# A second buffer for the summed expert rows: folding the first half of a mixture's output into the kept images while the second half scatters

## The chip, the cores and the metric

One core of one Trainium2 chip runs the whole program. The metric is the device time of one execution in microseconds; lower is better. Times of the kernel before are from three runs and from one profiled execution.

## What is computed

The input is 16 images of 128 channels and 28 x 28 pixels. A convolution block (layer norm over channels, 3 x 3 depthwise, 1 x 1 pointwise, each with batch norm, relu and pruning) is added to the input. Its result, read as 12,544 tokens of 128 values, goes through a mixture of 8 experts, and that is added too:

```python
logits = x_flat @ Wr
probs = jax.nn.softmax(logits, axis=0)
vals, idx = jax.lax.top_k(probs.T, C)            # 1,024 tokens for each of 8 experts
selected = x_flat[idx]
h = gelu(einsum('ecd,edf->ecf', selected, W1) + b1)
out_e = einsum('ecf,efd->ecd', h, W2) + b2
output = zeros_like(x_flat).at[idx].add(vals[..., None] * out_e)
...
x = x + conv(_ln_c(x)); t = _to_tokens(x)
t = t + ffn(_ln_t(t)); x = _from_tokens(t, x)
```

A token may be picked by several experts, so rows of different experts can fall on the same row of the sum. Within one expert all tokens differ.

## The kernel before

The program is written by hand for five engines, each with its own list of instructions and semaphores between them; nothing reorders it. It has four stages: the convolution by image (up to about 215 us), a search for each expert's threshold (to about 260 us), the experts (to 468 us) and the end.

**The images.** After its convolution every image stays in SBUF, channels by pixels, in `x1_all` (128 x 12,544). Token rows, normed, go to DRAM in `token_rows`. The DRAM tensor `moe_sum` (`y_dram`, L97), which takes the sums of the experts' rows, is zeroed image by image during this stage (L300).

**The experts.** GpSimd (POOL) issues all transfers by index, one instruction for 128 rows: `gather(e, half)` (L377 to L388) brings 4 times 128 token rows of expert e, `scatter(e)` (L390 to L404) sends 8 times 128 finished rows to `moe_sum`. Expert 0 writes its rows (L400), the others add theirs (L403, `compute_op=ALU.add`). From one expert to the next `scatter` waits until the last rows of the one before have landed (L393), since both may add to one row. The order on POOL is written out in L409 to L428; its end is gather(6, 0), scatter(3), gather(6, 1), scatter(4), gather(7, 0), scatter(5), gather(7, 1), scatter(6), scatter(7).

TensorE (PE) works on half an expert at a time: `turn_picked` (L794) turns 4 x 128 gathered rows into psA, ScalarE (ACT) copies them to `picked_T` (L573), `hidden` (L811) multiplies by the first weights, ACT applies gelu (L593), `down` (L827) multiplies by the second weights, VectorE (DVE) adds the bias (`bias_out`, L1250), `back` (L836) turns the result into rows in psA, and DVE scales them by the gate into `y_rows` (`weigh`, L1258). That releases half of `scatter(e)` (the semaphore `s_yr`). For the last expert `turn_picked(7, 0)` stands behind expert 6's `back`, and `turn_picked(7, 1)` between the two halves of `hidden` (L872, L892).

**The weights.** SyncE (SP) loads expert e's weights (L317, L318) when expert e - 2 is through `down` (L324); the last of these loads is expert 7's.

**The end.** When all rows have landed (L328, L329), SP loads `moe_sum` image by image into four buffers of SBUF (`load_y`, L332; two are `ln_tok`, two `x_pad`), PE turns each (7 transposes, `turn_back`, L909), DVE adds the kept image (`add_up`, L1301), ACT stores the result (L631). Four images are under way at once, each with two banks of PSUM (psB, psD, psA, psC).

psD holds two banks. During the experts it serves the ranks of the slots of later experts (L783, L789), the last of which are made during expert 4; after that it is free until the end.

## Time and profile before

| | |
|---|---|
| median of 3 runs | 509.84 us (508.53 to 510.12) |
| the profiled execution, its own time | 507.82 us |
| span in the profile, first to last instruction | 506.0 us |
| mean granted clock of TensorE | 0.845 of full speed |
| busy: PE, DVE, ACT, POOL | 359.5, 315.8, 273.8, 162.7 us |
| HBM read and written | 28.02 and 23.86 MB |

The profiled execution lies 2.0 us under the median of the runs. A time is counted from the start of the span. "Granted clock" is the clock of TensorE as a share of 2.4 GHz; it has two levels in the rows, 1.00 and 0.50, and a mean between them for a stretch that holds both. In a row of the timeline the first number is the start, the second the length from the first to the last of a group, and the brackets tell how long the engine idled before it and what ended the idling. POOL's time of an indirect transfer is the time that it takes to issue it, not the transfer's.

### The profile page before, as it was taken

What the parts mean: (1) busy time and instruction counts of PE and PEld (TensorE: products, weight loads), DVE (VectorE), ACT (ScalarE), POOL (GpSimd) and SP (SyncE); (2) the same over time, 40 slices, a digit from 0 to 9 for tenths busy, and PEclk for the clock granted to TensorE, in tenths of its full rate; (3) what the DMA queues carried; (4) which work ended last, traced back from release to release, by engine and by line L of the source; (5) the groups of instructions that cost most, each with busy time, mean ns of one, the idle gap of its engine ahead of it and who ended that gap; (6) DMA issues with size and microseconds to landing.
All of it is one profiled execution on the core that took longest, in us unless ns stands there. A gap on an engine that the chain in (4) does not pass through costs nothing.

```text
span 506.0 us, 6154 instructions
## 1 busy us (share of the span) xinstructions
PE 359.5 (71%) x1516; PEld 217.4 (43%) x1516; DVE 315.8 (62%) x1065; ACT 273.8 (54%) x587; POOL 162.7 (32%) x151
## 2 busy tenths in 40 slices
PE   4978999999999977520022789999991797470475
PEld 3636666656666645510011344444440343220363
DVE  5578999999999987678878557645720012020354
ACT  3367888889889966766630619456551242400000
POOL 4000000000000000000006777787888888867000
PEclk9999999999999995655555799999996699795755
DMA  4504655544555453340001232352443344324898
GB/s 105 189 1 147 196 184 182 189 165 161 168 186 163 133 165 104 118 118 1 0 0 44 55 89 57 97 79 50 78 85 38 41 86 36 43 27 36 262 405 351
DMA packets 33064, 58.59 MB, mean 116 GB/s; under 512 B 5864, under 2 KB 17296, under 8 KB 33040
## 3 DMA queue, kind: packets, MB, share of 16 engines
q1 hardware_dynamic: 20016, 43.15, 26.6%
q0 software_dynamic: 10368, 8.66, 12.2%
q10 hardware_dynamic: 2656, 6.51, 3.3%
q8 instruction: 9, 0.15, 0.1%
q14 instruction: 15, 0.12, 0.1%
HBM read 28.02 MB, written 23.86 MB: 103 GB/s over the span
## 4 chain that ended last, share of the span: by engine, by line
DVE 25%; issue 21%; POOL 19%; PE 15%; ACT 13%; DMA 7%; DVEq 1%; POOLq 0%; ACTq 0%; SPq 0%
POOL moe_sum L403 15%; DVE conv L964 5%; DVE row_st L928 4%; DMA x_pad<-moe_sum 4%; PE psB L822 2%; PE psC L832 2%; ACT signs L477 2%; ACT rows L451 2%; ACT x_in L551 2%; DVE ln_st L928 2%; DVE x L1104 1%; ACT ln_tok L515 1%; DMA moe_sum<-y_rows,slot_idx 1%; POOL picked L385 1%; PE psC L822 1%
## 5 line engine op out<-in xcount | busy, mean ns | idle before, releaser
L385 POOL DMA_INDIRECT picked<-token_rows,slot_idx x32 | 31.1, 972 | 270.7 <-issue 270.4
L652 PE MATMUL psC<-x_pad,tap_diag 128*128 128x392 f32 x256 | 91.7, 502 | 9.7 <-ACT x_pad L538 9.6
L403 POOL DMA_INDIRECT moe_sum<-y_rows,slot_idx x56 | 87.8, 1568 | 19.3 <-issue 16.5
L964 DVE SCALAR_TENSOR_TENSOR conv<-x_pad,taps_w,conv 128x784 f32<-128x784 f32 x64 | 66.1, 1032 | 0.1
L652 PEld LDWEIGHTS psC<-x_pad,tap_diag 128*128 128x128 f32 x256 | 46.3, 190 | 40.7 <-ACT x_pad L538 8.9
L1250 DVE TENSOR_SCALAR y_T<-psC,b_T 128x256 f32<-128x256 f32 x30 | 13.1, 480 | 78.3 <-PE psC L832 78.3
L832 PE MATMUL psC<-hid,w 128*128 128x512 f32 x120 | 55.3, 612 | 0.6 <-ACT hid L593 0.4
L593 ACT ACTIVATE hid<-psB,b_T 128x512 f32<-128x512 f32 x32 | 21.8, 686 | 37.4 <-PE psB L822 37.4
L573 ACT ACTIVATE picked_T<-psA 128x512 f32<-128x512 f32 x16 | 9.0, 595 | 58.4 <-PE psA L801 58.4
L451 ACT ACTIVATE rows<-psD,row_sm 112x128 f32<-112x128 f32 x98 | 35.7, 464 | 6.6 <-DVE row_sm L956 6.6
L822 PE MATMUL psB<-picked_T,w 128*128 128x512 f32 x64 | 34.2, 661 | 4.9 <-ACT picked_T L573 3.8
L515 ACT ACTIVATE ln_tok<-psA,ln_sm 112x128 f32<-112x128 f32 x98 | 35.4, 459 | 2.2 <-DVE ln_sm L956 2.2
L832 PEld LDWEIGHTS psC<-hid,w 128*128 128x128 f32 x120 | 22.9, 198 | 27.5 <-issue 26.9
L822 PE MATMUL psC<-picked_T,w 128*128 128x512 f32 x64 | 32.3, 617 | 0.0
L693 PE MATMUL psB<-act,pw_masked 128*128 128x392 f32 x64 | 27.1, 549 | 6.5 <-DVE pw_masked L1040 6.3
L593 ACT ACTIVATE hid<-psC,b_T 128x512 f32<-128x512 f32 x32 | 21.6, 686 | 12.8 <-PE psC L822 12.8
L762 PE MATMUL psA<-sign_sum,half_same 128*128 128x4 f16 x16 | 3.0, 188 | 34.8 <-ACT x_in L551 33.2
L928 DVE BATCH_NORM_STATS2 ln_st<-psA 112x6 f32<-112x128 f32 x98 | 20.9, 284 | 8.5 <-PE psA L665 8.3
L1143 DVE TENSOR_SCALAR_CACHE_REDUCE conv<-dist,cand 128x784 bf16<-128x784 f32 (+1 forms) x31 | 24.6, 830 | 1.1 <-DVE cand L1161 0.7
L964 DVE SCALAR_TENSOR_TENSOR conv<-x_pad,taps_w,psC 128x392 f32<-128x392 f32 x32 | 19.7, 617 | 4.8 <-PE psC L652 4.8
L460 ACT ACTIVATE act<-psB,fold 128x392 f32<-128x392 f32 x32 | 20.1, 680 | 3.6 <-PE psB L693 3.6
L551 ACT ACTIVATE signs<-odd_dist,cand 128x784 bf16<-128x784 f32 x16 | 15.2, 948 | 12.5 <-DVE cand L1161 12.5
(217 smaller groups left out, 687.9 us busy)
## 6 DMA issues: line engine op xcount, KB each, us to landing
token_rows<-rows SPq DMA_DIRECT2D x16, 416.5 KB, 3.0
x_in<-in_x_dram SPq DMA_DIRECT2D x16, 392.0 KB, 3.5
x_res<-in_x_dram SPq DMA_DIRECT2D x16, 392.0 KB, 4.4
moe_sum<-zero_rows SPq DMA_DIRECT2D x16, 392.0 KB, 4.9
x_all<-x SPq DMA_DIRECT2D x16, 392.0 KB, 2.9
out_dram<-act ACTq DMA_DIRECT2D x16, 392.0 KB, 6.3
w<-in_L_ffn_W_dram SPq DMA_DIRECT2D x16, 256.0 KB, 3.3
ln_tok<-moe_sum SPq DMA_DIRECT2D x8, 392.0 KB, 5.7
```

The lines of the kernel that those rows point to most:

```text
L385: nc.gpsimd.indirect_dma_start(out=picked_in[k][:, b, :], out_offset=None, in_=rows_dram, in_offset=bass.IndirectOffsetOnAxis(ap=slot_idx[ ...
L403: nc.gpsimd.indirect_dma_start(out=y_dram, out_offset=at, in_=y_rows[:, q, b, :], in_offset=None, compute_op=ALU.add).then_inc(s_sca[q], 16)
L451: ins = nc.scalar.activation(rows[:, q5, t * ROW:t * ROW + C], row_region(img5)[:, t, :], ACT.Identity, bias=row_sm[:, 6, t:t + 1], scale= ...
L515: ins = nc.scalar.activation(ln_tok[:, q, t * C:(t + 1) * C], ln_region(img)[:, t, :], ACT.Identity, bias=ln_sm[:, 6, t:t + 1], scale=ln_s ...
L551: ins = nc.scalar.activation(signs[:, lo:HW] if column == 3 else signs2[:, :], odd_dist[:, lo:HW].bitcast(F32), ACT.Sign, bias=cand[:, val ...
L593: nc.scalar.activation(hid[:, f, h * HS:(h + 1) * HS], hidden_bank[f], ACT.Gelu, bias=b1_T[:, ds(e * FT + f, 1)]).then_inc(s_gelu, 1)
L652: ins = nc.tensor.matmul(psC[:, h, 0:HALF].rearrange("c (h w) -> c h w", w=W), tap_diag[:, n, :], x_pad_v[:, q, y0:y0 + LINES, dx:dx + W], ...
L693: nc.tensor.matmul(psB[:, h, 0:HALF], pw_masked[:, q, :], act1[:, q, h * HALF:(h + 1) * HALF], start=True, stop=True).then_inc(s_pw, 1)
L822: nc.tensor.matmul(hidden_bank[f], w1[:, q, f * 128:(f + 1) * 128], picked_T[:, h * HS:(h + 1) * HS], start=True, stop=True).then_inc(s_l1, 1)
L832: ins = nc.tensor.matmul((psA if first else psC)[:, h, :], w2[:, q, f * C:(f + 1) * C], hid[:, f, h * HS:(h + 1) * HS], start=(f == 0), st ...
L928: ins = nc.vector.bn_stats(st[:, t, :], region[:, t, :])
L964: return nc.vector.scalar_tensor_tensor(o, x_pad_v[:, q, y0 + dy:y0 + dy + lines, dx:dx + W], taps_w[:, PE_TAPS + n:PE_TAPS + n + 1], acc, ...
```

## The change

A second DRAM tensor, `moe_sum_late`, is zeroed by 16 stores behind the first weight loads on SP's queue. Experts 0 to 3 scatter into `moe_sum`, experts 4 to 7 into `moe_sum_late`; expert 4, as the first there, writes its rows and does not add them. While the last four experts run, the first sums are folded into `x1_all`: SP loads them image by image, PE turns them into psD (`turn_first`, in two halves of 4 and 3 transposes, one for each bank), DVE adds each half in place (`add_first`). Each half waits until DVE has read the one before from the same bank. PE turns images 0 to 3 ahead of `turn_picked(7, 0)`, images 4 to 9 ahead of `turn_picked(7, 1)`, images 10 to 15 behind expert 7; DVE adds 0 to 9 ahead of expert 7's work and 10 to 15 behind it. The end is as before, with `moe_sum_late` in the place of `moe_sum`.

```diff
@@ -47,6 +47,7 @@
 UNROLL = 5
 BUFS = 4
 ENDS = 4
+SECOND = E // 2
 
 
 def steps(eng, step):
@@ -95,6 +96,8 @@
 
         rows_dram = nc.dram_tensor("token_rows", (N, ROW), F32).ap()
         y_dram = nc.dram_tensor("moe_sum", (N, C), F32).ap()
+        late_dram = nc.dram_tensor("moe_sum_late", (N, C), F32).ap()
+        late_t = late_dram.rearrange("(p i t) c -> p i t c", p=P, t=TPI)
         rows_t = rows_dram.rearrange("(p i t) c -> p i t c", p=P, t=TPI)
         y_t = y_dram.rearrange("(p i t) c -> p i t c", p=P, t=TPI)
 
@@ -246,7 +249,9 @@
         s_t3, s_m3, s_mom3, s_std3, s_sc3, s_n3, s_lg, s_rl = (sem(n) for n in (
             "row_tokens", "row_math", "row_moments", "row_std", "row_scale", "row_normed", "logits_ready", "row_logits"))
         s_rows = pair_of("rows_stored")
-        s_yz = sem("y_zeroed")
+        s_yz, s_lz = sem("y_zeroed"), sem("late_y_zeroed")
+        s_yf = [sem(f"first_y_loaded{k}") for k in range(ENDS)]
+        s_fd, s_fk = sem("first_y_turned"), sem("first_y_added")
         s_sp, s_sd, s_se, s_cand, s_cnt, s_tot, s_rnd = (sem(n) for n in (
             "search_turned", "search_math", "exps_summed", "candidates", "counted", "totals", "rounds"))
         s_ltt, s_ltc = sem("logits_turned"), sem("logits_T_ready")
@@ -320,17 +325,30 @@
 
             for q in range(2):
                 load_w(q, q)
+            for img in range(B):
+                sp.dma_start(late_t[:, ds(img, 1), :, :].rearrange("p i t c -> p (i t) c"),
+                             zero_rows[:, :].rearrange("p (t c) -> p t c", c=C)).then_inc(s_lz, 16)
             for e in range(2, E):
                 sp.wait_ge(s_l2, (e - 1) * 2)
                 load_w(e, e % 2)
 
 
+            for q in range(2):
+                sp.wait_ge(s_sca[q], 16 * SB * SECOND // 2)
+            for img in range(B):
+                k = img % ENDS
+                if img >= ENDS:
+                    sp.wait_ge(s_fd, (img - ENDS) * 2 + 2)
+                sp.dma_start(y_in[k].rearrange("p (t c) -> p t c", c=C),
+                             y_t[:, ds(img, 1), :, :].rearrange("p i t c -> p (i t) c")).then_inc(s_yf[k], 16)
+            sp.wait_ge(s_fd, 2 * B)
+
             sp.wait_ge(s_sca[0], 16 * SB * E // 2)
             sp.wait_ge(s_sca[1], 16 * SB * E // 2)
 
             def load_y(img, k):
                 sp.dma_start(y_in[k].rearrange("p (t c) -> p t c", c=C),
-                             y_t[:, ds(img, 1), :, :].rearrange("p i t c -> p (i t) c")).then_inc(s_yl[k], 16)
+                             late_t[:, ds(img, 1), :, :].rearrange("p i t c -> p (i t) c")).then_inc(s_yl[k], 16)
 
             for k in range(ENDS):
                 load_y(k, k)
@@ -389,18 +407,23 @@
 
             def scatter(e):
                 q = e % 2
-                if e >= 1:
+                if e == SECOND:
+                    pool.wait_ge(s_lz, 16 * B)
+                elif e >= 1:
                     pool.wait_ge(s_sca[1 - q], (e + 1) // 2 * (16 * SB))
+                if e == SECOND + 1:
+                    pool.wait_ge(s_sca[q], SECOND // 2 * (16 * SB))
+                sums = y_dram if e < SECOND else late_dram
                 for b in range(SB):
                     if b % 4 == 0:
                         pool.wait_ge(s_yr, e * 2 + (b // 4 + 1))
                         pool.sem_inc(s_pool, 1)
                     at = bass.IndirectOffsetOnAxis(ap=slot_idx[:, e, b:b + 1], axis=0)
-                    if e == 0:
-                        nc.gpsimd.indirect_dma_start(out=y_dram, out_offset=at, in_=y_rows[:, q, b, :],
+                    if e in (0, SECOND):
+                        nc.gpsimd.indirect_dma_start(out=sums, out_offset=at, in_=y_rows[:, q, b, :],
                                                      in_offset=None).then_inc(s_sca[q], 16)
                     else:
-                        nc.gpsimd.indirect_dma_start(out=y_dram, out_offset=at, in_=y_rows[:, q, b, :],
+                        nc.gpsimd.indirect_dma_start(out=sums, out_offset=at, in_=y_rows[:, q, b, :],
                                                      in_offset=None, compute_op=ALU.add).then_inc(s_sca[q], 16)
 
             for q in range(2):
@@ -870,6 +893,8 @@
                 pe.wait_ge(s_w1[q], use * 16 + 16)
                 for h in range(2):
                     if isinstance(e, int) and e == E - 1 and h == 1:
+                        for img in range(4, 10):
+                            turn_first(img)
                         turn_picked(e, h)
                     slot_work = ({2: first_ties}, {1: slot_ranks})[h] if ahead else {}
                     hidden(e, q, h, slot_work)
@@ -889,12 +914,29 @@
                         down(e, q, h)
                         back(e, h, False)
                 if late:
+                    for img in range(4):
+                        turn_first(img)
                     turn_picked(e + 1, 0)
+
+            def turn_first(img):
+                if img == 0:
+                    pe.wait_ge(s_idx, E * 2)
+                pe.wait_ge(s_yf[img % ENDS], img // ENDS * 16 + 16)
+                for a, tiles in enumerate(BANK_TILES):
+                    if img:
+                        pe.wait_ge(s_fk, img * 2 + a - 1)
+                    for t in tiles:
+                        ins = nc.tensor.transpose(psD[:, a, (t % 4) * P:(t % 4 + 1) * P],
+                                                  y_in[img % ENDS][:, t * C:(t + 1) * C], ident[0:P, 0:P])
+                    ins.then_inc(s_fd, 1)
 
             first_expert()
             for e in range(1, E):
                 expert(e, e % 2, e // 2, e + 3 < E, e + 1 < E)
-
+            for img in range(10, B):
+                turn_first(img)
+
+            pe.wait_ge(s_fk, 2 * B)
 
             pe.wait_ge(s_gelu, E * 2 * FT)
             pe.wait_ge(s_idx, E * 2)
@@ -1286,12 +1328,22 @@
             bias_out(0, 1)
             weigh(0, 0, 0, 1)
             slots_d(3)
+            def add_first(img):
+                for a, (lo, n) in enumerate(((0, 4 * P), (4 * P, 3 * P))):
+                    dve.wait_ge(s_fd, img * 2 + a + 1)
+                    kept = x1_all[:, img * HW + lo:img * HW + lo + n]
+                    nc.vector.tensor_tensor(kept, psD[:, a, 0:n], kept, ALU.add).then_inc(s_fk, 1)
+
             for e in range(1, E):
+                if e == E - 1:
+                    for q in range(2):
+                        dve.wait_ge(s_x1c[q], 16 * B // 2)
+                    for img in range(10):
+                        add_first(img)
                 expert(e, e % 2, e // 2, e + 3 < E, e >= E - 2)
-
-
-            for q in range(2):
-                dve.wait_ge(s_x1c[q], 16 * B // 2)
+            for img in range(10, B):
+                add_first(img)
+            dve.wait_ge(s_fk, 2 * B)
 
             def add_up(img, k, turn):
                 dve.wait_ge(s_ft, img + 1)
```

On PE, from the end of expert 6 (`L843`, in the new program `L866`, is `back`; `L801`/`L824` is `turn_picked`; `L822`/`L845` is `hidden`; `L832`/`L855` is `down`) to the end of expert 7. Before:

```order
L843 MATMUL psA<-ident,y_T 128x128 x4
L801 MATMUL psA<-ident,x_res 128x128 x4
L822 MATMUL psB<-picked_T,w 128x512 x2
L822 MATMUL psC<-picked_T,w 128x512 x2
L801 MATMUL psA<-ident,x_res 128x128 x4
```

And now (`L929` is `turn_first`):

```order
L866 MATMUL psA<-ident,y_T 128x128 x4
L929 MATMUL psD<-ident,ln_tok 128x112 x14
L929 MATMUL psD<-ident,x_pad 128x112 x14
L824 MATMUL psA<-ident,x_res 128x128 x4
L845 MATMUL psB<-picked_T,w 128x512 x2
L845 MATMUL psC<-picked_T,w 128x512 x2
L929 MATMUL psD<-ident,ln_tok 128x112 x14
L929 MATMUL psD<-ident,x_pad 128x112 x14
L929 MATMUL psD<-ident,ln_tok 128x112 x14
L824 MATMUL psA<-ident,x_res 128x128 x4
```

Four images (28 transposes) now stand between expert 6 and the first half of expert 7, and six (42) between its two halves.

On SP, with the waits of each row, from expert 7's weights on. Now (`L342` loads the first sums, `L350` the late ones):

```order
L322 DMA w<-in_L_ffn_W_dram 128x512 [waits out_sums]
L323 DMA w<-in_L_ffn_W_dram 128x4x128
L342 DMA ln_tok<-moe_sum 112x896 [waits rows_scattered1,rows_scattered0]
L342 DMA ln_tok<-moe_sum 112x896
L342 DMA x_pad<-moe_sum 112x896 x2
L342 DMA ln_tok<-moe_sum 112x896 [waits first_y_turned] x2
L342 DMA x_pad<-moe_sum 112x896 [waits first_y_turned] x2
...
L350 DMA ln_tok<-moe_sum_late 112x896 [waits rows_scattered1,rows_scattered0,first_y_turned]
```

The sixteen loads of the first sums stand behind expert 7's weights, four of them free to go at once and each later one behind the turning of the image four before it; the first late load waits for all three.

## Rows read from the trace of the kernel before

**Rows 1.** The page: lines of the chain that ended last, shares of the span

```profile
POOL moe_sum L403 15%; DVE conv L964 5%; DVE row_st L928 4%; DMA x_pad<-moe_sum 4%; PE psB L822 2%; PE psC L832 2%; ACT signs L477 2%; ACT rows L451 2%; ACT x_in L551 2%; DVE ln_st L928 2%; DVE x L1104 1%; ACT ln_tok L515 1%; DMA moe_sum<-y_rows,slot_idx 1%; POOL picked L385 1%; PE psC L822 1%
```

**Rows 2.** Timeline of POOL (start, length) from expert 4's scatter to expert 7's last

```profile
394.25 1.62 POOL L403 DMA_INDIRECT moe_sum<-y_rows,slot_idx  x1 [0.30 <-issue]
...
429.29 1.02 POOL L385 DMA_INDIRECT x_res<-token_rows,slot_idx  x1 [0.31 <-issue]
...
434.39 1.62 POOL L403 DMA_INDIRECT moe_sum<-y_rows,slot_idx  x1 [0.30 <-issue]
...
451.67 1.55 POOL L403 DMA_INDIRECT moe_sum<-y_rows,slot_idx  x1 [2.58 <-DMA moe_sum<-y_rows,slot_idx]
...
464.72 1.57 POOL L403 DMA_INDIRECT moe_sum<-y_rows,slot_idx  x1 [0.31 <-issue]
```

**Rows 3.** The chain in order of time: start, length, what

```profile
447.53 3.33 DMA moe_sum<-y_rows,slot_idx
```

**Rows 4.** Timeline of PE, expert 6's end and expert 7

```profile
422.98 0.83 PE L843 MATMUL psA<-ident,y_T 128*128 128x128 f32 x4 [0.58 <-DVE y_T L1250]
424.65 0.66 PE L801 MATMUL psA<-ident,x_res 128*128 128x128 f32 x4 [0.84 <-DVE y_rows L1258]
...
427.83 1.88 PE L822 MATMUL psC<-picked_T,w 128*128 128x512 f32 x4
435.88 1.09 PE L801 MATMUL psA<-ident,x_res 128*128 128x128 f32 x4 [6.16 <-DMA x_res<-token_rows,slot_idx]
...
443.29 3.67 PE L832 MATMUL psC<-hid,w 128*128 128x512 f32 x8
```

**Rows 5.** Timeline of DVE, last rows of expert 6, first of expert 7

```profile
423.90 0.69 DVE L1258 TENSOR_TENSOR y_rows<-psA,gate 128x512 f32<-128x512 f32 x1 [0.59 <-issue]
...
448.46 0.69 DVE L1258 TENSOR_TENSOR y_rows<-psA,gate 128x512 f32<-128x512 f32 x1 [0.59 <-issue]
```

**Rows 6.** Timeline of the end, its first loads and transposes

```profile
468.08 0.80 SPq L332 DMA_DIRECT2D ln_tok<-moe_sum  x2
...
471.96 1.54 PE L909 MATMUL psB<-ident,ln_tok 112*128 112x112 f32 x7 [18.75 <-DMA ln_tok<-moe_sum]
...
478.00 0.89 PE L909 MATMUL psB<-ident,ln_tok 112*128 112x112 f32 x7 [1.19 <-DVE act L1301]
```

**Rows 7.** Stretches: length, busy us of PE, PEld, DVE, ACT, POOL, clock, DMA, GB/s

```profile
225.00:260.00 35.00, 4.57 (x32) 2.52 (x32) 28.20 (x116) 23.23 (x56) 0.00 (x0) 0.50 0.00 0
...
424.00:430.00 6.00, 4.33 (x12) 1.86 (x12) 0.60 (x1) 2.82 (x5) 5.08 (x4) 1.00 0.45 40
476.00:484.50 8.50, 4.15 (x28) 3.19 (x28) 4.04 (x8) 0.00 (x0) 0.00 (x0) 0.87 0.97 345
484.50:493.00 8.50, 7.05 (x32) 5.68 (x33) 4.16 (x8) 0.00 (x0) 0.00 (x0) 0.50 1.03 404
```

**Rows 8.** Groups of instructions on POOL: the two kinds of scatter

```profile
L403 POOL DMA_INDIRECT moe_sum<-y_rows,slot_idx x56 | 87.8, 1568 | 19.3 <-issue 16.5 <-DMA moe_sum<-y_rows,slot_idx 2.6 <-DVE slot_idx L1234 0.3
...
L400 POOL DMA_INDIRECT moe_sum<-y_rows,slot_idx x8 | 7.9, 982 | 3.0 <-issue 3.0
```

**Rows 9.** DMA issues: KB each, median us to landing

```profile
moe_sum<-zero_rows SPq DMA_DIRECT2D x16, 392.0 KB, 4.9
```

**Rows 10.** Timeline of SP's queue: expert 7's weights

```profile
405.55 0.33 SPq L317 DMA_DIRECT2D w<-in_L_ffn_W_dram  x1
```

**Rows 11.** Forms of the end's transposes and adds: ns min/median/max

```profile
L909 PE MATMUL psB<-ident,ln_tok x28: 258/394/446, 472.0 to 495.3; 112*128 112x112 f32 x28
...
L1301 DVE TENSOR_TENSOR act<-psB,x_all x8: 496/561/625, 473.6 to 497.5; 128x448 f32<-128x448 f32 x4, 128x336 f32<-128x336 f32 x4
```

**Rows 12.** Timeline of ACT, between the halves of expert 7

```profile
437.00 0.60 ACT L573 ACTIVATE picked_T<-psA 128x512 f32<-128x512 f32 x1 [6.48 <-PE psA L801]
...
440.64 0.67 ACT L593 ACTIVATE hid<-psB,b_T 128x512 f32<-128x512 f32 x1
...
442.46 0.69 ACT L593 ACTIVATE hid<-psC,b_T 128x512 f32<-128x512 f32 x1 [0.22 <-PE psC L822]
```

## The prediction

> **What bounds the kernel now.** I read the chain of waits first, by line: POOL's adding scatter holds 15% of the span, more than any other line [rows 1]. Then POOL's timeline. From expert 4's scatter at 394.25 to expert 7's last at 464.72 its instructions follow each other with 0.3 us between them, broken once: expert 7's scatter starts at 451.67 after 2.58 us of waiting for a landing [rows 2]. That landing is expert 6's last, 447.53 + 3.33 = 450.86, so POOL starts 0.8 us after what it waits for [rows 2, 3]. The reader should see that up to there POOL is the bound, and how little the others have in hand.
>
> For that I read PE. It is through with expert 6 at 422.98 + 0.83 = 423.8, does the first half of expert 7 from 424.65 to 427.83 + 1.88 = 429.7, then idles 6.16 us until the last gathered rows are there, and goes on at 435.88 [rows 4]. DVE has the first rows of expert 7 ready at 448.46 + 0.69 = 449.15 [rows 5], 2.5 us before POOL can take them. So PE can lose 6.2 us in front of 435.88, and 1.7 us more (449.15 + 0.8 against 451.67), before the end moves. The end from 468.08 on is transfers: all DMA engines busy (share 1.03), 404 GB/s [rows 6, 7].
>
> **What it removes.** Expert 4's eight scatters write and no longer add. An adding scatter takes 1.568 us on POOL, a writing one 0.982 [rows 8]: 8 x 0.586 = 4.7 us less. All of POOL's work behind it comes 4.7 us earlier: the last gather is issued by 429.7 and not 434.4, expert 6's rows have landed at 446.2, and scatter 7 could start at 447.0. The end itself does not shrink: it loads, turns, adds and stores the same 16 images. If expert 7's rows were in time, the whole gain would be 4.7 us.
>
> **What costs nothing.** Sixteen stores of 392 KB of zeros go out behind the first weights. Between 225 and 260 us DMA carries nothing [rows 7]; a store lands in 4.9 us [rows 9] and several run at once. Their first waiter is scatter 4, near 394. Without that cover they would delay expert 2's weights, which stand behind them on SP. The waits that replace scatter 4's old one are met long before. The first four loads of sums go out behind expert 7's weights, at 405.55 plus an issue or two [rows 10]; they have some 17 us until PE wants them.
>
> **What is added on PE's path.** This decides. Ten images are turned ahead of expert 7's second half. For one image PE needs 0.89 us at the full clock [rows 6]. But each bank holds one half-image: PE may not write the next before DVE has added the last. A single transpose takes 0.258 us [rows 11], a further one (0.89 - 0.258) / 6 = 0.105, so four take 0.57. DVE's add of four takes 0.625 [rows 11], the handing over 0.09 one way (PE ends at 423.81, DVE starts at 423.90) and 0.06 the other (DVE ends at 424.59, PE starts at 424.65) [rows 4, 5]. One round of the first bank, and so one image, is 0.57 + 0.09 + 0.63 + 0.06 = 1.35 us. The bounds: DVE's two adds of an image, 0.625 + 0.496 less their overlap in its queue, some 1.04 as an estimate, from below; at the half clock seven transposes take 1.54 [rows 6], a single one 0.446 [rows 11], so four take 0.99 and the round is 1.77, from above. I take 1.35, because PE comes to it at the full clock (1.00 from 424 to 430, [rows 7]).
>
> Step by step: the first four images start at 423.8 and take 3 x 1.35 + 0.89, plus 0.15 because DVE is busy with expert 6's rows until 424.59 [rows 5]: 428.9. Expert 7's first half takes the 5.06 us it took before (424.65 to 429.71): 434.0. Six images take 5 x 1.35 + 0.89 = 7.6: 441.6. The gathered rows wait by then; before, PE stood here at 435.88.
>
> From there to the first rows of expert 7 it was 449.15 - 435.88 = 13.27 us. PE had idled and begun at the half clock (four transposes 1.09 us against 0.66, [rows 4]), and two gelus of ACT had to wait about 0.2 us each for it [rows 12]. At the full clock that is 0.8 us less, and no more, since ACT's own 3.0 us between 437.60 and 440.64 stays [rows 12]. So the rows are ready at 441.6 + 12.5 = 454.1, and scatter 7 starts at 454.9 in place of 451.67: **3.2 us later**. What is queued behind the turning is all of expert 7, on PE, ACT and DVE, and POOL waits for it. POOL's 4.7 us are then spent waiting; that the writing scatter is cheaper is worth nothing here.
>
> After that nothing more is lost. Scatter 7's last issue comes 13.05 us after its first [rows 2], the late loads 3.36 us after that (468.08 - 464.72): 471.3. Expert 7's second half keeps PE until about 459 (a `down` of 3.67 us, [rows 4], and a `back`); the last six images end 7.6 us later, near 467, four microseconds ahead of the late loads. Loads 8 and 9 of the first sums wait for images 4 and 5: issued near 435, wanted near 439.4, 4.5 us for what took 3.9 at the end (468.08 to 471.96) and 4.9 as a store [rows 6, 9]. That may cost half a microsecond, and is inside the range.
>
> The sum is 507.82 + 3.2 = 511.0 against the profiled execution. That lies 2.0 us under the median of 509.84, so against the median it is 513.0.
>
> **The clock.** From 476 to 484.5 PE turns images with pauses, busy 4.15 of 8.5 us, and the granted clock goes from 1.00 to 0.50 within the stretch; from 484.5 to 493 it is busy 7.05 of 8.5 and stays at 0.50 [rows 7]. The Trainium skill, page "TensorE: Matmul & The Clock Gate", section "A second HAM failure mode: psum-queue depth-cycling", says that a kernel that cycles through PSUM banks with short idle times of TensorE between its groups falls back to the low clock and pays for warming up again. By that rule the sum would be the first rival's 516.6. I go by the row of 424 to 430, where PE works with pauses too and keeps 1.00 [rows 7], and give the fall a chance of its own.
>
> **The rivals.**
> - *The clock falls during the six images.* For it: the end's rows above. Against: the row of 424 to 430, and full matmuls between the two groups. The six images then take 5 x 1.77 + 1.54 = 10.4 and not 7.6, and the 0.8 us of a warm PE are lost: 3.2 + 2.8 + 0.8 = 6.8 us, 516.6. With the first four images at the half clock too (3 x 0.42 + 0.65 = 1.9) it is 8.7, 518.5.
> - *The images overlap better.* DVE's pair of adds sets the pace, 1.04 us an image, and bank waits vanish. Then PE reaches expert 7's second half at 439.1, and scatter 7 starts at 452.4: 0.7 us late, 510.6, no change that can be told. The transposes' times in the profile are modelled, which speaks for it; that the second bank gives only three transposes of cover speaks against it.
> - *Expert 7's rows are in time and POOL keeps the bound*: 4.7 us faster, 505.1. The place is scatter 7's first issue; the mechanism decides from the point where DVE has the rows by 446.2, so PE must stand at the second half by 433.7. From 438.4 on the gain is gone. For it: POOL is the bound all along. Against: ten images at PE's own 0.89 and the first half's 5.06 alone end at 437.8. It needs PE to be much cheaper than these rows say.
> - *The writing scatter is no cheaper in company of the loads.* Then the change does not do what it promises; POOL still has 3 us in hand at scatter 7 and the time is that of the forecast, so it has no chance of its own.
>
> **How the numbers follow.** Forecast 0.44, falling clock 0.20, better overlap 0.22, POOL as bound 0.14. The bound of what can be told from no change is 0.3%, 1.5 us. Forecast and falling clock are slower, 0.64; better overlap is the same, 0.22; the last is faster, 0.14. The predicted time is 513.0. The range leaves out the last rival and the worst of the clock: 509.0 (better overlap, less the scatter of the runs) to 518.5 (all ten images at the half clock).
>
> **What would show it.** Right: POOL idles several microseconds before scatter 7, ended by DVE's expert 7 rows and not by a landing; PE's 42 transposes fill the time before the last `turn_picked`, about 1.35 us an image, at clock 1.00; scatter 4 at 0.98 us each; late loads near 471. Wrong: scatter 7 still starts behind a landing, near 447; or images at 1.8 us each and a clock of 0.50; or PE waiting for loads of the first sums; or a shorter end.

## The result, and the profile after

| | before | changed |
|---|---|---|
| median (range), first comparison | 508.69 us (507.82 to 510.31, 10 runs) | 515.68 us (513.55 to 516.41, 9 runs) |
| ratio, with its 95% interval | | 1.0123 (1.0104 to 1.0141) |
| median (range), the same program again | 509.66 us (29 runs) | 515.11 us (513.09 to 521.22, 12 runs) |
| ratio, with its 95% interval | | 1.0094 (1.0055 to 1.0133) |
| profiled execution, its span | 507.82, 506.0 us | 515.94, 514.1 us |

The change makes the kernel about 1% slower. The forecast was 513.0 us, slower, with 3.2 us more than the profiled execution of before; the direction and the place came out, and the loss is about twice as large: 7.0 and 5.5 us between the medians, 5.7 us in the traces below. The profile that belonged to the first comparison (521.31 us) was 2.4 us later already at the first gather (271.76 us against 269.37), so the rows here are of the second profiled execution, 515.94 us.

The chain of waits by line, changed kernel; it answers to [rows 1]:

```profile
POOL moe_sum L426 6%; PE psC L855 6%; DMA x_pad<-moe_sum_late 5%; DVE conv L1006 4%; DVE row_st L970 4%; PE psB L845 4%; ACT rows L474 3%; PE psC L845 2%; PE psC L675 2%; ACT signs L500 2%; ACT x_in L574 2%; ACT act L483 2%; POOL moe_sum_late L426 2%; DVE ln_st L970 2%; PE psD L929 1%
```

POOL's adding scatter (now L426) holds 8% of the span on the chain, where it held 15%. POOL's timeline, changed kernel, from the first of expert 4's scatters to the first of expert 7's; it answers to [rows 2] (L423 is the writing scatter):

```profile
396.46 0.98 POOL L423 DMA_INDIRECT moe_sum_late<-y_rows,slot_idx  x1 [0.30 <-issue]
...
431.74 1.62 POOL L426 DMA_INDIRECT moe_sum_late<-y_rows,slot_idx  x1 [0.30 <-issue]
...
459.93 1.55 POOL L426 DMA_INDIRECT moe_sum_late<-y_rows,slot_idx  x1 [13.53 <-DVE y_rows L1300]
```

The writing scatters do take 0.98 us. But POOL, which waited 2.58 us for a landing before expert 7's scatter, now waits 13.53 us for expert 7's rows. What they waited for stands on PE (L929 `turn_first`, L824 `turn_picked`, L845 `hidden`, L855 `down`); the rows answer to [rows 4]:

```profile
426.22 0.84 PE L929 MATMUL psD<-ident,ln_tok 112*128 112x112 f32 x7
...
430.61 1.48 PE L929 MATMUL psD<-ident,x_pad 112*128 112x112 f32 x7 [0.52 <-DVE x_all L1335]
431.88 1.06 PE L824 MATMUL psA<-ident,x_res 128*128 128x128 f32 x4
433.68 3.75 PE L845 MATMUL psB<-picked_T,w 128*128 128x512 f32 x4 [0.73 <-issue]
437.23 2.03 PE L845 MATMUL psC<-picked_T,w 128*128 128x512 f32 x4
439.09 0.84 PE L929 MATMUL psD<-ident,ln_tok 112*128 112x112 f32 x7
440.45 0.86 PE L929 MATMUL psD<-ident,ln_tok 112*128 112x112 f32 x7 [0.52 <-DVE x_all L1335]
...
446.31 0.89 PE L929 MATMUL psD<-ident,ln_tok 112*128 112x112 f32 x7 [0.84 <-DVE x_all L1335]
447.04 0.60 PE L824 MATMUL psA<-ident,x_res 128*128 128x128 f32 x4
...
453.28 1.95 PE L855 MATMUL psC<-hid,w 128*128 128x512 f32 x4 [1.26 <-ACT hid L616]
```

The windows over the same stretch, changed kernel (length, busy time of PE, PEld, DVE, ACT, POOL, then the granted clock, DMA share, GB/s):

```profile
428.00:430.00 2.00, 1.48 (x14) 1.18 (x13) 1.31 (x4) 0.00 (x0) 1.70 (x2) 1.00 0.85 240
430.00:432.00 2.00, 1.48 (x9) 1.42 (x9) 1.31 (x3) 0.00 (x0) 1.39 (x3) 0.67 0.92 222
432.00:434.00 2.00, 1.27 (x6) 0.90 (x5) 0.64 (x2) 0.60 (x1) 1.70 (x2) 0.50 1.07 261
434.00:436.00 2.00, 2.00 (x3) 0.83 (x3) 0.00 (x0) 0.15 (x1) 1.70 (x2) 0.50 1.01 227
436.00:438.00 2.00, 2.00 (x4) 0.87 (x3) 0.00 (x0) 0.98 (x2) 1.70 (x2) 0.62 0.63 68
438.00:440.00 2.00, 1.93 (x10) 0.96 (x8) 0.32 (x1) 1.55 (x3) 1.70 (x2) 1.00 0.46 40
```

Within the fourth of the first four images the granted clock goes from 1.00 to 0.50, 1.2 GHz (that image takes 1.48 us and not 0.86), and stays there while PE is at the first four matmuls of `hidden`: they take 3.75 us, against the 1.88 to 1.96 that four take at 1.00. Step by step, from the first image on:

| step on PE | forecast | measured |
|---|---|---|
| four images | 5.1 | 431.88 - 426.22 = 5.7 |
| first half of expert 7 | 5.06 | 439.09 - 431.88 = 7.2 |
| six images | 7.6 | 447.04 - 439.09 = 7.95 |
| to scatter 7 | 13.3 | 459.93 - 447.04 = 12.9 |

The four differences are 0.6, 2.1, 0.3 and -0.4: 2.6 us on top of the forecast 3.2, so 5.8 (5.7 before rounding). The 0.6 and the 2.1 are both the fall of the clock: the fourth image takes 0.62 us longer than the third, and the first half behind it runs into 0.50. The sum is the difference of the two traces too: from the start of expert 6's last `back` to scatter 7 it was 451.67 - 422.98 = 28.69 us [rows 2, 4], and is 459.93 - 425.56 = 34.37. The other 2.6 us between the two spans lie ahead of that point (425.56 against 422.98). Five profiles whose programs are the same up to there, two of this kernel and three of experiments, reach it between 423.11 and 428.90, and the profiled execution of before lay under its own median: I put this part down to the single executions. From scatter 7 to the end nothing moved: 506.0 - 451.67 = 54.3 us before, 514.1 - 459.93 = 54.2 now. SP's queue in the changed kernel, the zeros and the first late loads:

```profile
220.01 19.33 SPq L329 DMA_DIRECT2D moe_sum_late<-zero_rows  x16
...
476.25 0.78 SPq L350 DMA_DIRECT2D ln_tok<-moe_sum_late  x2
```

### The profile page after: what moved, and what is told of

It reads as the page before. It is cut to its first block, busy times and chain, and to the rows that moved or that the text cites. A ratio compares the mean times of both kernels' runs of the same rounds, so it can differ in the third digit from the quotient of the medians.

```text
span 519.5 us, 6462 instructions
## 1 busy us (share of the span) xinstructions
PE 381.1 (73%) x1628; PEld 232.5 (45%) x1628; DVE 332.4 (64%) x1097; ACT 274.3 (53%) x587; POOL 157.7 (30%) x151
## 4 chain that ended last, share of the span: by engine, by line
PE 25%; DVE 24%; issue 17%; ACT 14%; POOL 10%; DMA 7%; DVEq 1%; POOLq 0%; ACTq 0%; SPq 0%
POOL moe_sum L426 6%; PE psC L855 6%; PE psB L845 4%; DVE conv L1006 4%; DVE row_st L970 4%; DMA x_pad<-moe_sum_late 4%; PE psC L845 3%; ACT rows L474 3%; PE psC L675 2%; ACT signs L500 2%; ACT act L483 2%; ACT x_in L574 2%; POOL moe_sum_late L426 2%; DVE ln_st L970 2%; DVE x L1146 2%
## 5 line engine op out<-in xcount | busy, mean ns | idle before, releaser
L675 PE MATMUL psC<-x_pad,tap_diag 128*128 128x392 f32 x256 | 95.6, 519 | 9.6 <-ACT x_pad L561 9.5
L675 PEld LDWEIGHTS psC<-x_pad,tap_diag 128*128 128x128 f32 x256 | 47.9, 197 | 42.5 <-ACT x_pad L561 9.0
L855 PE MATMUL psC<-hid,w 128*128 128x512 f32 x120 | 55.3, 611 | 0.6 <-ACT hid L616 0.4
L426 POOL DMA_INDIRECT moe_sum_late<-y_rows,slot_idx x24 | 37.5, 1562 | 22.0 <-DVE y_rows L1300 15.0
L845 PE MATMUL psB<-picked_T,w 128*128 128x512 f32 x64 | 36.6, 702 | 5.7 <-ACT picked_T L596 4.6
L426 POOL DMA_INDIRECT moe_sum<-y_rows,slot_idx x24 | 37.7, 1571 | 7.3 <-issue 7.0
L855 PEld LDWEIGHTS psC<-hid,w 128*128 128x128 f32 x120 | 22.8, 197 | 27.5 <-issue 26.8
L845 PE MATMUL psC<-picked_T,w 128*128 128x512 f32 x64 | 32.4, 618 | 0.0
L1335 DVE TENSOR_TENSOR x_all<-psD,x_all 128x448 f32<-128x448 f32 (+1 forms) x32 | 16.6, 561 | 12.3 <-PE psD L929 12.3
```

Source lines behind the costliest of these rows:

```text
L426: nc.gpsimd.indirect_dma_start(out=sums, out_offset=at, in_=y_rows[:, q, b, :], in_offset=None, compute_op=ALU.add).then_inc(s_sca[q], 16)
L675: ins = nc.tensor.matmul(psC[:, h, 0:HALF].rearrange("c (h w) -> c h w", w=W), tap_diag[:, n, :], x_pad_v[:, q, y0:y0 + LINES, dx:dx + W], ...
L845: nc.tensor.matmul(hidden_bank[f], w1[:, q, f * 128:(f + 1) * 128], picked_T[:, h * HS:(h + 1) * HS], start=True, stop=True).then_inc(s_l1, 1)
L855: ins = nc.tensor.matmul((psA if first else psC)[:, h, :], w2[:, q, f * C:(f + 1) * C], hid[:, f, h * HS:(h + 1) * HS], start=(f == 0), st ...
```

## Experiments

Theory, formed on these rows: the change loses because turning stands on PE's path to expert 7's rows, and loses more than forecast because the clock falls as the first four images end. The rival: something else that the change adds costs the difference (the second tensor's zeros, the loads' traffic, the writing scatter). Single executions lie up to some microseconds apart ahead of this stretch, so scatter 7 is counted below from the start of scatter 3, which has the same work on POOL ahead of it in all of these kernels: 451.67 - 374.17 = 77.50 us before [rows 2], 459.93 - 376.35 = 83.58 in the changed kernel. Its first instruction before:

```profile
374.17 1.62 POOL L403 DMA_INDIRECT moe_sum<-y_rows,slot_idx  x1 [0.30 <-issue]
```

**The same program once more**, with no edit.

> The changed kernel once more, for a second profile of it. Path theory (ten images turned on PE ahead of expert 7's second half set when scatter 7 starts): 514 to 516 us, scatter 7 starts 6 to 8 us later against expert 6's first transposes than before, PE's images at 1.38 us each. Side-cost theory (zero stores, second buffer and the longer program cost time by themselves): part of the 6 to 7 us shows ahead of expert 5, outside the stretch with the images.

515.11 us, ratio 1.0094 (1.0055 to 1.0133); its profile is the one above. The profile of the first comparison shows the same fall at the same place in the program: its first half of expert 7 takes 6.95 us. There the clock is at 0.50 from 452 to 456 us too, behind the six images, and POOL waits 14.96 us.

**No folding.** The second tensor, its zeros and the writing scatter stay; loads, turning and adding of the first sums are out.

```diff
-            for img in range(B):
...
-                sp.dma_start(y_in[k].rearrange("p (t c) -> p t c", c=C),
-                             y_t[:, ds(img, 1), :, :].rearrange("p i t c -> p (i t) c")).then_inc(s_yf[k], 16)
...
-                        for img in range(4, 10):
-                            turn_first(img)
...
-                    for img in range(4):
-                        turn_first(img)
...
-            for img in range(10, B):
-                turn_first(img)
...
-                    for img in range(10):
-                        add_first(img)
...
-            for img in range(10, B):
-                add_first(img)
```

> The changed kernel without the folding: the first sums are neither loaded, turned nor added, so the output lacks the rows of experts 0 to 3; zero stores, second buffer and the writing scatter of expert 4 stay. Path theory: 4.7 us faster than the kernel before, about 504.0, scatter 7 starting at about 447 behind the landing of expert 6's last rows. Side-cost theory: at least half of that is lost, 506.5 or more, and the loss is seen ahead of expert 5.

503.71 us (503.25 to 509.06, 6 runs), ratio 0.9878 (0.9824 to 0.9933). POOL's timeline of this kernel (L416 is its adding scatter):

```profile
446.98 1.55 POOL L416 DMA_INDIRECT moe_sum_late<-y_rows,slot_idx  x1 [2.60 <-DMA moe_sum_late<-y_rows,slot_idx]
```

and its first late loads on SP:

```profile
463.37 0.80 SPq L340 DMA_DIRECT2D ln_tok<-moe_sum_late  x2
```

Scatter 7 starts 4.69 us sooner than before [rows 2], behind a landing as before, and the late loads 4.71 us sooner than at 468.08 [rows 6]. Counted from scatter 3 it is 446.98 - 374.32 = 72.66 us, 4.84 sooner. That is the whole of the 8 x 0.586 us of the writing scatter. So zeros, second tensor and writing scatter cost nothing on the path, and all that the changed kernel loses comes from the folding. The loads of the first sums are out too here, so this run doesn't part them from the turning; that they cost little by themselves is seen in the changed kernel, where of the six images between the halves only image 9 waits longer than the others (0.84 us against 0.52), and below, in a kernel that makes all sixteen loads and is as fast as this one.

**The six images behind expert 7**, with the six already there; four stay ahead of its first half. DVE's adds move with them.

```diff
                     if isinstance(e, int) and e == E - 1 and h == 1:
-                        for img in range(4, 10):
-                            turn_first(img)
                         turn_picked(e, h)
...
-            for img in range(10, B):
+            for img in range(4, B):
                 turn_first(img)
```

> Images 4 to 9 are turned and added behind expert 7 and not between its halves. Path theory: PE reaches expert 7's second half at about 434 to 436, scatter 7 starts near 447 to 450, but twelve images behind expert 7 keep PE until about 467 to 469, and the late loads wait for them: 508 to 510 us, within 1.5 us of the kernel before. Side-cost theory: still 4 us or more above the kernel before.

513.62 us (510.95 to 519.12, 12 runs), ratio 1.0068 (1.0032 to 1.0105): a miss. The profiled execution is the fastest of the twelve, 510.95. PE in this kernel (here `turn_first` is L927):

```profile
423.78 0.84 PE L927 MATMUL psD<-ident,ln_tok 112*128 112x112 f32 x7
...
428.87 0.60 PE L824 MATMUL psA<-ident,x_res 128*128 128x128 f32 x4
...
431.99 1.88 PE L845 MATMUL psC<-picked_T,w 128*128 128x512 f32 x4
...
450.79 0.84 PE L927 MATMUL psD<-ident,ln_tok 112*128 112x112 f32 x7
...
453.81 0.86 PE L927 MATMUL psD<-ident,x_pad 112*128 112x112 f32 x7 [0.52 <-DVE x_all L1333]
455.19 1.54 PE L927 MATMUL psD<-ident,x_pad 112*128 112x112 f32 x7 [0.52 <-DVE x_all L1333]
...
469.49 1.54 PE L927 MATMUL psD<-ident,x_pad 112*128 112x112 f32 x7 [0.25 <-DVE x_all L1333]
```

and the granted clock behind expert 7:

```profile
454.00:456.00 2.00, 1.48 (x12) 1.30 (x11) 1.11 (x3) 0.00 (x0) 1.70 (x2) 0.76 0.90 186
456.00:470.00 14.00, 12.01 (x56) 9.47 (x56) 8.54 (x16) 0.00 (x0) 5.33 (x4) 0.50 0.86 211
```

The first part did what was wanted: scatter 7 started at 447.69. But twelve images in a row bring the clock down too: from 455.19 on each takes 1.54 us in a round of 1.79, and all twelve 471.03 - 450.79 = 20.2 us where twelve at 1.38 are 16.6. SP waits for the last turning and starts the late loads at 471.06, later than the 468.08 of before [rows 6]: the loss moved from expert 7's rows to the buffers of the end. These rows show one thing more: in this execution the same four images at the same place (428.87 - 423.78 = 5.09 us, the forecast's term) left the clock at 1.00, and the first half of expert 7 took 433.87 - 428.87 = 5.0 us, as before. So the fall behind the four images is not bound to come in each execution. It also shows what the first half takes behind the same four images without the fall.

**Pauses filled**: behind each of the first ten images a spare matmul that nobody reads, so that PE doesn't pause between images. It tells the clock from the rest of the turning.

```diff
                     ins.then_inc(s_fd, 1)
+                if img < 10:
+                    spare = psB[:, 0, :] if img < 4 else psA[:, 1, :]
+                    nc.tensor.matmul(spare, ident[:, :], w2[:, 0, :], start=True, stop=True)
```

> The changed kernel with one spare matmul of 128 x 512 behind each of the first ten images, into a bank of PSUM that nobody reads, to fill the half microsecond in which PE waits for DVE; the result is not changed. Clock theory (3 of the 6 to 7 us lost are the fall of the granted clock to 0.50 around the images): clock 1.00 from expert 6's end to expert 7's, 3 us faster than the changed kernel, about 512. Rival (the clock costs nothing, the rounds alone set the time): 515 or slower.

515.94 us (512.95 to 520.84, 12 runs), ratio 1.0101 (1.0057 to 1.0146): no gain. PE in this kernel (L934 is the spare matmul):

```profile
426.10 0.84 PE L929 MATMUL psD<-ident,ln_tok 112*128 112x112 f32 x7
426.77 1.04 PE L934 MATMUL psB<-w,ident 128*128 128x512 f32 x2
...
432.39 0.60 PE L824 MATMUL psA<-ident,x_res 128*128 128x128 f32 x4
...
437.23 0.84 PE L929 MATMUL psD<-ident,ln_tok 112*128 112x112 f32 x7
...
446.97 0.60 PE L824 MATMUL psA<-ident,x_res 128*128 128x128 f32 x4
```

and its granted clock where the changed kernel had 0.50:

```profile
434.00:436.00 2.00, 2.00 (x6) 0.82 (x5) 0.00 (x0) 0.89 (x2) 1.70 (x2) 1.00 1.02 220
```

The clock part of the theory holds in this stretch: at 1.00 the first half takes 437.23 - 432.39 = 4.84 us, not 7.2. But the filling costs what it gives: the four images take 6.3 us (5.7 without it), the six 9.7 (7.95), and PE reaches expert 7's second half 20.87 us after the first image, against 20.82. The time expected here missed because the filling itself is that dear.

**Only the first four filled.**

```diff
+                if img < 4:
+                    nc.tensor.matmul(psB[:, 0, :], ident[:, :], w2[:, 0, :], start=True, stop=True)
```

> The changed kernel with the spare matmul behind the first four images alone. Clock theory: expert 7's first half then runs at clock 1.00 and takes 5 us and not 7.2, at 0.16 us more for each of four images; scatter 7 starts 1.5 us sooner than in the changed kernel, 513.5 or so. Rival (the half clock there costs nothing): as the changed kernel or 0.6 us slower.

514.26 us (513.41 to 515.75, 6 runs), ratio 1.009 (1.0054 to 1.0125). PE in this kernel:

```profile
431.71 0.60 PE L824 MATMUL psA<-ident,x_res 128*128 128x128 f32 x4
...
436.56 0.84 PE L929 MATMUL psD<-ident,ln_tok 112*128 112x112 f32 x7
...
443.60 1.57 PE L929 MATMUL psD<-ident,ln_tok 112*128 112x112 f32 x7 [0.67 <-DMA ln_tok<-moe_sum]
444.96 1.06 PE L824 MATMUL psA<-ident,x_res 128*128 128x128 f32 x4
446.70 3.77 PE L845 MATMUL psB<-picked_T,w 128*128 128x512 f32 x4 [0.69 <-ACT picked_T L596]
...
452.29 3.67 PE L855 MATMUL psC<-hid,w 128*128 128x512 f32 x8
```

The first half is whole again (436.56 - 431.71 = 4.85), and the clock now falls behind the six images: the last of them takes 1.57 us, and from the second half's transposes to its `down` it is 452.29 - 444.96 = 7.3 us against 453.28 - 447.04 = 6.2. The fall has moved and not gone. Counted from the first image, scatter 7 starts 0.2 us sooner than in the changed kernel (458.94 - 425.42 against 459.93 - 426.22), where 1.5 us was expected: a miss.

**Into the waits that PE has anyway.** If the turning only costs where PE is late, it should cost nothing where PE waits for gathered rows. In the changed kernel PE still idles 14.83 us between the two `turn_picked` of expert 6, up to 397.86. Three experiments fold there. For the sums to be whole by then, they take three experts (`SECOND = 3`). The first turns six images between the two `turn_picked` of expert 6, four between the halves of expert 7 and six behind it:

```diff
-SECOND = E // 2
+SECOND = 3
+GAP1, GAP2 = 6, 10
...
+                if img == GAP1 + ENDS:
+                    sp.wait_ge(s_l2, (E - 2) * 2)
+                    load_w(E - 1, (E - 1) % 2)
...
                     for h in range(2):
+                        if e == 5 and h == 1:
+                            for img in range(GAP1):
+                                turn_first(img)
                         turn_picked(e + 1, h)
...
-                    for img in range(4):
-                        turn_first(img)
```

> The buffers are split behind expert 2 and not behind expert 3, so expert 3 is the one that writes, and the first sums are complete near 372 us. Six images are turned while PE waits for expert 6's second gathered half (idle 381 to 395.7 before), four while it waits for expert 7's second half (idle 429.7 to 435.9 before), six behind expert 7; SP loads expert 7's weights between the loads of sums. Path theory: all images lie in time in which PE waited anyway, POOL stays the bound, scatter 7 starts near 447 behind a landing, and the whole 4.7 us are kept: 503.5 to 505 us, faster than both kernels. Rival (folding costs its time wherever it stands, through DMA, DVE or the clock): 508 us or more.

505.14 us (502.85 to 507.84, 10 runs), ratio 0.9918 (0.9889 to 0.9947). The folding now costs nearly nothing: scatter 7 starts at 448.89, 73.00 us behind scatter 3 (448.89 - 375.89) where it is 72.66 without folding. It still starts behind DVE's rows (after 2.85 us) and not behind a landing, as was expected. PE waits for the gathered rows as before, up to 397.02, and its DMA issues of 380 to 400 us (count, median us from issue to landing) tell why not less:

```profile
x_in<-token_rows,slot_idx POOLq DMA_INDIRECT x4, 6.5
```

In the changed kernel the same gather lands in this time:

```profile
x_in<-token_rows,slot_idx POOLq DMA_INDIRECT x4, 2.6
```

The Trainium skill, page "DMA: Bandwidth & Descriptors", section "Issuing engines are not separate DMA queues", says that transfers from SP, ScalarE and GpSimd end up on the same 16 DMA engines and interleave there. The two rows agree: GpSimd's gathers take 2.5 times as long beside SP's loads of sums.

**The same with five, three and eight images** (`GAP1, GAP2 = 5, 8`), so that expert 7's half comes sooner.

> As the run with six and four images, with five and three in the two gaps and eight behind expert 7. Path theory: the gaps have more room, but eight images behind expert 7 end between 460 (1.38 us each) and 463 us (1.79 us each, at the half clock), just ahead of the late loads at about 463.4: 503.5 to 505.5. Rival as there: 508 or more.

503.88 us (502.77 to 505.48, 6 runs), ratio 0.9884 (0.9847 to 0.9921): the lowest median of all that compute the whole, and the folding is free: the kernel without it has 503.71, and scatter 7 comes 448.36 - 375.64 = 72.72 us behind scatter 3, against 72.66. POOL, and PE between the halves of expert 6 and of expert 7 (here L429 adds, L933 is `turn_first`, L827 `turn_picked`):

```profile
448.36 1.55 POOL L429 DMA_INDIRECT moe_sum_late<-y_rows,slot_idx  x1 [2.62 <-DMA moe_sum_late<-y_rows,slot_idx]
```

```profile
387.77 0.86 PE L933 MATMUL psD<-ident,ln_tok 112*128 112x112 f32 x7 [0.52 <-DVE x_all L1344]
395.26 1.09 PE L827 MATMUL psA<-ident,x_in 128*128 128x128 f32 x4 [6.62 <-DMA x_in<-token_rows,slot_idx]
...
431.25 0.86 PE L933 MATMUL psD<-ident,x_pad 112*128 112x112 f32 x7 [0.52 <-DVE x_all L1344]
434.13 1.09 PE L827 MATMUL psA<-ident,x_res 128*128 128x128 f32 x4 [2.03 <-DMA x_res<-token_rows,slot_idx]
```

Scatter 7 starts behind a landing again, so POOL has the bound back. The first row is the fifth image in a row, still at 0.86 us. Behind both groups PE still waits for gathered rows, 6.62 and 2.03 us: the turning lies wholly in waits. The eight images behind expert 7 end at 464.38, the last two at the half clock (1.54 us for the last), just ahead of the first late load at 464.69. The medians of this and the one before differ by 1.3 us, and their intervals overlap.

**Loads held back**: four, four and eight images; the loads from image 4 on stand behind expert 7's weights, which keeps SP's traffic away from the gather.

```diff
-GAP1, GAP2 = 5, 8
+GAP1, GAP2 = 4, 8
...
-                if img == GAP1 + ENDS:
+                if img == ENDS:
```

> The split behind expert 2 again, with four images in the first gap, four in the second and eight behind expert 7; the loads of images 4 and on are held back behind expert 7's weights, so none is under way when expert 6's second half is gathered. Contention theory (the gathered rows landed 5.7 and 6.5 us after issue in the two runs before, against 2.6, because the loads of sums share the DMA engines with them): landing near 2.6 us again, PE idle ahead of expert 6's second half at most 4 us more than that run's images leave. POOL stays the bound either way: 503.5 to 505 us. Rival (the gather is late for another reason, the writing scatter ahead of it): still 5 to 6 us.

507.74 us (506.37 to 514.0, 12 runs), ratio 0.9949 (0.9914 to 0.9985): a miss. The gather's landing, in the DMA issues of 376 to 400 us:

```profile
x_in<-token_rows,slot_idx POOLq DMA_INDIRECT x5, 2.5
```

So the loads beside it had stretched it. But the held loads go out at 403 and 404 us, just where expert 4's scatter has to land. POOL:

```profile
414.44 1.63 POOL L429 DMA_INDIRECT moe_sum_late<-y_rows,slot_idx  x1 [2.83 <-DMA moe_sum_late<-y_rows,slot_idx]
...
435.28 1.62 POOL L429 DMA_INDIRECT moe_sum_late<-y_rows,slot_idx  x1 [1.05 <-DMA moe_sum_late<-y_rows,slot_idx]
...
452.52 1.55 POOL L429 DMA_INDIRECT moe_sum_late<-y_rows,slot_idx  x1 [2.58 <-DVE y_rows L1304]
```

POOL, the bound, now waits 2.83 and 1.05 us for landings where it waited for nothing in the other two (0.30 us between instructions). Counted from scatter 3, scatter 7 starts 452.52 - 376.50 = 76.02 us later, 3.3 more than with five and three images, and the two waits are 3.3 us longer than the usual 0.30. The last wait, 2.58 us for rows, is no longer than the landing takes there in the others (2.60 and 2.62), so it adds nothing; but the gather of expert 7's second half, beside the loads of images 8 to 11, landed in 5.3 us, against 2.8 with five and three images, and PE waited 6.61 us for it. A stretched gather was covered by PE's wait; a stretched scatter of the engine that sets the end is not.

## Why the prediction was right, and where it was not

- The medians, 515.68 and 515.11, lie in the range of 509.0 to 518.5, and the forecast of slower came out. The point of 513.0 was missed by 2.1 to 2.7 us, against a forecast loss of 3.2; the range holds the medians because its upper end was set by the rival of the falling clock.
- **What bounds the kernel**: as read. Without folding, scatter 7 starts at 446.98, where the prediction had 447.0 (that close by chance, as single executions differ by more), and 4.84 us sooner counted from scatter 3, for a forecast of 4.7. The rival in which the change doesn't do what it says is out.
- **What costs nothing**: shown by the same kernel. The zeros took SP 19.3 us near 220 us, in the search.
- **Where the loss arises**: as forecast, POOL waits for DVE's rows of expert 7, and PE's turning stands ahead of them.
- **An image's round**: forecast 1.35, measured 1.38 (439.09 to 440.45 is 1.36, the next three 1.38 or 1.39). Of the late buffers, 8 and 9, the second cost 0.3 us (0.84 us idle against 0.52), inside the half allowed. The rival in which images overlap better, at 1.04, is out.
- **The term that was mis-sized**: "Expert 7's first half takes the 5.06 us it took before". It took 7.2, because the granted clock had fallen to 0.50 as PE came to it; with the images' pauses filled it took 4.84 at 1.00. The prediction had the fall as a rival, but at the six images, with the first four only as its worst case and without a price for the matmuls behind them, and read the row of 424 to 430 at 1.00 [rows 7] as evidence that the turning would keep the clock. That row holds `hidden`'s matmuls and 1.7 us of pause; the images are a series of 0.86 us of transposes in each 1.38. The rows of before that are nearest to such a series are the end's, 476 to 493 us, and there the clock fell [rows 7].
- **The last step**, 13.3 us from the second half to scatter 7, came out at 12.9.
- The Trainium skill's rule of the prediction (page "TensorE: Matmul & The Clock Gate", section "A second HAM failure mode: psum-queue depth-cycling") was weighed and set aside. The rows of the changed kernel agree with it, 0.50 from the fourth image on, and so do the twelve images behind expert 7; the four images of that same execution and the five between expert 6's halves, which kept 1.00, do not, and neither do ten more series told below. By that rule the time would have been 516.6, by the forecast's row 513.0; measured are 515.68 and 515.11. That 516.6 came nearer is in part luck: it put the loss into the six images, and they kept 1.00 in the profile shown (0.86 to 0.89 us each). The fall deserved more than its 0.20, and a place ahead of the first half.

What stays open: why the four images bring the clock down in one execution and not in another. Of the three profiled executions that have them unfilled and ahead of expert 7, two show the fall and one does not. The eight profiles with folding hold nineteen series of four or more images turned one behind the other without spare matmuls. In twelve of them, of four to six images, the clock is at 1.00 until the last image is turned. In seven it falls: three times at the fourth image, once each at the fifth, sixth and seventh, and once as the sixth ends. All three series of eight or twelve images are among the seven. Two of the series that kept it, by the last of six images each, behind expert 7 in the changed kernel and with six and four images:

```profile
470.19 0.87 PE L929 MATMUL psD<-ident,x_pad 112*128 112x112 f32 x7 [0.52 <-DMA x_pad<-moe_sum]
...
459.15 0.86 PE L933 MATMUL psD<-ident,x_pad 112*128 112x112 f32 x7 [0.52 <-DVE x_all L1344]
```

So neither the round of 1.38 us nor the number of images, up to six, tells by itself whether the clock falls. Whether this makes the spread of the changed kernel's runs was not tried.

## What to carry to other kernels

Work that is moved off the end belongs into a wait that its engine has anyway: the folding of 16 images cost 11.4 us where ten of them stood ahead of the last expert's rows (515.11 against 503.71 without it), and 0.2 us with eight of them in PE's waits for gathered rows (503.88). Price each step that follows inserted work at both clock levels when that work is a series of short groups with pauses; the cost can fall on the dense matmuls behind it. When loads are moved, ask whose transfer they run beside: one that is waited for with slack can be stretched, one on the bound's own chain cannot.

## What the runs showed of the hardware

- Series of images, each seven transposes of 0.86 us in a round of 1.38, brought the granted clock from 1.00 to 0.50 in seven of nineteen cases, among them both times in the changed kernel's first four images, and left it at 1.00 in the other twelve, of four to six images. Behind a fall the matmuls that came next took 3.75 us for four, in place of 1.96.
- In one execution each, with the pauses of the first four images filled the fall came at the next six; with those of all ten filled the clock kept 1.00 from 426 to 453 us, and the filling cost as much as the fall.
- An indirect gather of 128 rows lands in 2.5 to 2.6 us with none of SP's loads beside it, and in 4.4 to 6.5 (median of four) where direct loads of 392 KB were under way beside most of it: 5.0 in the changed kernel, 6.5 with six and four images.
